# Softmax row maxima turned on VectorE in 32x32 blocks, weight halves and turned outputs on other engines

## The chip, the cores and the metric

The kernel runs on one core of a Trainium2 chip. The metric is the device time of one execution in microseconds; the kernel before takes 1446.76 us (median of 3 runs, 1446.25 to 1447.71).

## The reference

An attention layer is gated by a mixture-of-experts layer, on x of 2048 tokens by 128:

```
xn = layernorm(x)
q, k, v = split(xn @ w_qkv.T)                 # 16 heads of 64
q = q*cos + rotate_half(q)*sin + fenc         # k the same
attn = softmax(q k^T / 8)                     # 2048 x 2048 for each head
s = (attn v) @ w_out.T + b_out
g = silu(routed + shared experts(xn))
out = x + s * g
```

Roughly the first 205 us of the kernel are the expert layer (the gate); all the rest is attention, which is what the change touches.

## The kernel before, in words

**Numbers.** Every factor is kept as a high half and a low half in fp16 (`qk_hi`, `qk_lo`; `w_hi`, `w_lo`; `ph`, `pl`), and products are sums over halves. The exponential needs each query's maximum over all 2048 keys first, so the scores are computed twice: once coarsely for the maximum (the item "max"), once fully. The negated maximum goes in as two more rows of the contraction: rows 64 and 65 of `qm2` hold its high and low half, against a constant 32768 in `km2`.

**Tiling.** Two heads form a pair; there are 8 pairs. A head has 4 units, each 512 queries, so a pair has 8 units (0 to 7; the code counts a pair from unit 1 to unit 8, and unit 8 is unit 0 of the next pair). A unit has 8 steps, each of two 128-key tiles. `U` is the unit, `s` the step in it, `sl` the step in the head, `L` the step in the pair.

**A step.** TensorE computes the two score tiles of step L+3 (`scores`, lines 566 and 567, first tile 1, then tile 0), with a max item after each (line 402, 512 keys for 128 queries). Then it multiplies step L's probabilities with v (24 small matmuls, lines 590 to 593), and between these does one or two other items. ScalarE takes the exponential into `ph` (725), then again in fp32, for GpSimd into `pf` (733) or for VectorE back into PSUM (736). GpSimd and VectorE subtract to get `pl` (1095, 972). VectorE reduces each max item to one column (866). Every engine works through a fixed order, and semaphores join them.

**Items.** `items` (line 80) is the shared list of side work of each step, and every engine walks it. A max item of unit U+2 stands in two slots of each step from s = `MAX_AT` on. "turn_max" at s = 2 turns the finished maxima of unit U+1. The head's next projection comes in four items "proj" at sl 0, 2, 6, 8, thus at steps 0, 2 and 6 of units 0 and 4 and at step 0 of units 1 and 5. "v" comes at sl 15, 17, 21, 23. "turn_o" and "out_proj" (units 5 to 8, at s = 4 and 6) turn a normalised output and multiply it with `w_out`. An item gets one of three banks `ps_a`; TensorE may write it when the item three places before has been read (`aux_before`, semaphore `aux_free`, line 393).

**The maxima.** `combine_max` (967) reduces 128x16 partial maxima into `max_n`. TensorE turns them by a matmul with the identity (406) into 4x128. VectorE makes the high and low half (873, 875) into `max_r`, and two DMAs of the sync engine SP (321) put them into the rows of `qm2`. TensorE waits for them before the first score tile of the unit (558), which is at step 5 of the unit before, as the scores run three steps ahead.

**The projection.** VectorE turns the item with cosine and sine (881, 883; before that it waits at 880 for the low part of chunk c-2). SP swaps rows by four DMAs (314, `swap`). GpSimd adds (1086, 1088, `rope_add`, at sl 3, 5, 9, 11), ScalarE makes the high half (669), GpSimd the low one (1062, `low_part`, two steps after its sum), and SP moves the result into `qm1`, `km1`, `qm2`, `km2` (304, 306) in units 1 and 5. In the sync engine's program the waits and DMAs stand in the order of `items`: at step 2 of units 0 and 4 first the rows of maxima, then the swap.

**The weights.** `split_weights` (855, 857) makes the halves of the next head's weights on VectorE at sl 27, thus at step 3 of units 3 and 7.

Of the kernel before, what the change touches and what calls it, by code (L numbers as in the profile page):

```python
# [7 lines left out]
F32 = mybir.dt.float32  # L8
# [41 lines left out]
MAX_AT = 2  # L50
# [51 lines left out]
THIRD = {"v": 2, "turn_max": 5, "proj": 3, "turn_o": 3, "out_proj": 4}  # L102
# [9 lines left out]

PRE = head_items() + max_items(0) + [("turn_max", 0)] + max_items(1)[:2 * (STEPS - MAX_AT)]
FIRST = PRE.index(("turn_max", 0)) + 4


def program(nc, x, w_head, wqkv_all, wf, bf, four, cos, sin, w_out, b_out, rw, rb, w1, b1, w2, b2, sb2,
            expand, eye, out):
    ctx = ExitStack()
    with ctx:  # L120
# [83 lines left out]
        max_n = sb("max_n", [P, 2, P], F32)  # L204
        max_r = sb("max_r", [QT, 2, 2, P], F16)
# [36 lines left out]
        w_loaded, w_high, w_split = sem("w_loaded"), sem("w_high"), sem("w_split")  # L242
        wo_loaded = sem("wo_loaded")
        aux_ready, aux_free = sem("aux_ready"), sem("aux_free")
# [4 lines left out]
        max_ready, max_high, max_rows = sem("max_ready"), sem("max_high"), sem("max_rows")  # L249
# [28 lines left out]
        def _(sp):  # L278
# [29 lines left out]
            def swap(c, consumed):  # L308

                sp.wait_ge(aux_free, consumed)  # L310
                for h in range(2):
                    for odd in range(2):
                        to, of = h * DH + (1 - odd) * DH // 2, h * DH + odd
                        sp.dma_start(swapped[to:to + DH // 2, c % 2, :], turn2[of:h * DH + DH:2, c % 2, :]).then_inc(swap_done[c % 2], DMA)

            def max_row(U, consumed):

                a, qc = (U // NQ) % 2, U % NQ
                sp.wait_ge(aux_free, consumed)
                for part in range(2):  # L320
                    sp.dma_start(qm2[a][DH + part:DH + part + 1, qc * QC:(qc + 1) * QC]
                                 .rearrange("o (t q) -> o t q", t=QT),
                                 max_r[:, U % 2, part, :]).then_inc(max_rows, DMA)

            def unit(U, g, k, last):
                qc, hd = U % NQ, U // NQ
                a = hd % 2
                if U == 1:
                    sp.wait_ge(aux_ready, k)
                    sp.dma_start(wo_sb[:], w_out[g]).then_inc(wo_loaded, DMA)  # L330
                for s in range(STEPS):
# [6 lines left out]
                    if qc == 1 and s == MAX_AT and not (last and a == 1):  # L338
# [19 lines left out]
            k = 0  # L358
            for it in PRE:
                k += 1  # L360
                if it[0] == "turn_max":
                    max_row(0, k)
# [15 lines left out]
        def _(pe):  # L378
# [7 lines left out]
            def aux(it, k, g, hn, wo_count, turned):  # L386
# [4 lines left out]
                if k >= 2:  # L391

                    pe.wait_ge(aux_free, aux_before(k))
# [9 lines left out]
                elif kind == "turn_max":  # L403
                    U = it[1]
                    pe.wait_ge(max_ready, U + 1 + UNITS * g)
                    last = mm(dst[:, 0:P], max_n[:, U % 2, :], eye_sb[:], start=True, stop=True)
# [6 lines left out]
                elif kind == "v":  # L413
                    for i in range(VT):
                        t = slice((VT * it[1] + i) * P, (VT * it[1] + i + 1) * P)
                        last = mm3(dst[:, i * DH:(i + 1) * DH], xh16[:, t], xl16[:, t], w_hi[:, P:], w_lo[:, P:])
                elif kind == "turn_o":
                    pe.wait_ge(o_ready, NQ + it[1] + 1 + UNITS * g)
                    for i in range(QT):
                        last = nc.tensor.transpose(dst[:, i * P:(i + 1) * P], o_sb[:, QT * it[1] + i, :], eye_sb[:])  # L420
                else:
                    pe.wait_ge(aux_free, turned)
# [128 lines left out]
            def scores(L, i, g):  # L551
# [14 lines left out]
                mm(dst, km1[a][:, kt], qm1[a][:, q], start=True, stop=False)  # L566
                last = mm(dst, km2[a][0:DH + 2, kt], qm2[a][0:DH + 2, q], start=False, stop=True)  # L567
# [70 lines left out]
        def _(act):  # L638
# [98 lines left out]

            def take_sums(U, g):
# [4 lines left out]
            def unit(U, g, last):  # L743
                for s in range(STEPS):
# [5 lines left out]
                    elif sums:  # L750
                        sums()
                    sl = STEPS * (U % NQ) + s
                    if sl - 1 in ADD_AT and not (last and U // NQ == 1):
                        high_part(ADD_AT.index(sl - 1), U // NQ + 1 + 2 * g, False)

            for L in range(LEAD):
                exp_step(L, 0)
            unit(0, 0, False)
            for g in range(PAIRS - 1):
                for U in range(1, UNITS + 1):  # L760
                    unit(U, g, False)
            for U in range(1, UNITS):
                unit(U, PAIRS - 1, True)
# [3 lines left out]
        def _(dve):  # L767
# [84 lines left out]
            def split_weights(hn):  # L852

                dve.wait_ge(w_loaded, DMA * (hn + 1))
                V.tensor_scalar(w_hi[:], w_in[:], wmax[:, 3:4], None, ALU.mult).then_inc(w_high, 1)
                dve.wait_ge(w_high, hn + 1)
# [3 lines left out]
            def aux(it, k, g, hn, first, vpar):  # L860
                kind = it[0]
                src = aux_bank(k)
                dve.wait_ge(aux_ready, k + 1)
# [3 lines left out]
                elif kind == "turn_max":  # L867
                    U = it[1]
                    if not (isinstance(g, int) and U + UNITS * g < 2):

                        dve.wait_ge(max_rows, 2 * DMA * (U - 1) + 2 * DMA * UNITS * g)
                    src = src[0:QT, 0:P]
# [18 lines left out]
                elif kind == "turn_o":  # L891
                    V.tensor_copy(ot_sb[:], src).then_inc(aux_free, 1)
                else:
# [50 lines left out]
            split_weights(0)  # L944
# [20 lines left out]
            def combine_max(U, g, k):  # L965
                dve.wait_ge(aux_free, k)
                V.tensor_reduce(max_n[:, U % 2, 0:QT], max_p[:, U % 2, :, :], AX.X, ALU.max, negate=True).then_inc(max_ready, 1)
# [36 lines left out]
            def finish(c, k):  # L1004

                dve.wait_ge(ld_again, DMA)
                dve.wait_ge(aux_free, k)
# [7 lines left out]
            for k in range(4, len(PRE)):  # L1015
                aux(PRE[k], k, 0, 0, True, 0)
                if PRE[k] == ("v", NV - 1):
                    V.memset(s_acc[:], 0.0)
                    link(V.memset(max_n[:], 0.0))
                if PRE[k] == ("max", 0, QT - 1, KC - 1):  # L1020
                    combine_max(0, 0, k + 1)
                if k == FIRST + 5:
                    low_probs(0, 0)
            low_probs(1, 0)
            split_weights(1)
# [16 lines left out]
        def _(pool):  # L1042
# [53 lines left out]

            def normalise(U, g):
# [7 lines left out]
            def unit(U, g, k, last):  # L1105
# [3 lines left out]
                for s in range(STEPS):  # L1109
# [15 lines left out]
            k = len(PRE)  # L1125
            for L in range(LEAD - 1):
# [63 lines left out]
```

## Time and profile before

| | |
|---|---|
| median of 3 runs | 1446.76 us |
| the profiled execution | 1445.59 us, its span 1443.8 us |
| PE (TensorE matmul) busy | 1366.8 us, 95% |
| DVE (VectorE) busy | 1292.4 us, 90% |
| ACT (ScalarE) busy | 1147.9 us, 80% |
| POOL (GpSimd) busy | 1106.9 us, 77% |
| mean granted TensorE clock | 0.980 of full speed |
| chain that ended last | PE 63%, DVE 22%, POOL 5%, issue 4%, ACT 3%, DMA 2% |

The span runs from the first to the last instruction of the profiled execution; the time beside it holds what lies around it. PE is a matmul, PEld its weight load, and "busy" is time with an instruction running. Matmuls overlap, so a busy PE is not PE at its peak. In the rows below, `<-` between tiles reads "written from", and `<-` before an engine names what ended the wait.

### The profile page before, as it was taken

How to read it: one execution, taken by the hardware profiler on the slowest of the kernel's cores; microseconds unless marked ns; L12 is line 12 of the kernel's file. 1: busy time of each engine (PE TensorE's matmuls, PEld its weight loads, DVE VectorE, ACT ScalarE, POOL GpSimd, SP SyncE). 2: the span in 40 equal slices, each digit the busy share in tenths (PEclk: the TensorE clock that was granted, in tenths of full speed). 3: DMA queues.
4: the chain of work that ended last, by engine and by line, in shares of the span. 5: the costliest groups of instructions: out<-in, count | busy, mean ns of one | idle time of the engine just before them, and what ended most of it. 6: DMA issues, size and time to landing. Idle time of an engine off the chain costs nothing.

```text
span 1443.8 us, 42094 instructions
## 1 busy us (share of the span) xinstructions
PE 1366.8 (95%) x17520; PEld 901.5 (62%) x17520; DVE 1292.4 (90%) x2324; ACT 1147.9 (80%) x1784; POOL 1106.9 (77%) x978
## 2 busy tenths in 40 slices
PE   7879968999999999999999999999999999999997
PEld 5658733666666666666665666566666666666665
DVE  6859878999999999999999999999999999999894
ACT  3724314988899888988898889888988899888986
POOL 2657753979697978888788879787979797969766
PEclk9989977999999999999999999999999999999998
DMA  7000020202030302020121212120202030303101
GB/s 248 3 0 1 15 62 15 65 16 63 9 70 9 68 7 61 21 59 21 36 45 31 48 26 56 24 56 17 65 17 63 11 70 10 70 4 67 39 2 30
DMA packets 45902, 57.94 MB, mean 40 GB/s; under 512 B 10960, under 2 KB 30064, under 8 KB 44912
## 3 DMA queue, kind: packets, MB, share of 16 engines
q1 hardware_dynamic: 45712, 55.25, 16.2%
q8 instruction: 138, 2.26, 0.7%
q14 instruction: 52, 0.43, 0.1%
HBM read 12.09 MB, written 1.05 MB: 9 GB/s over the span
## 4 chain that ended last, share of the span: by engine, by line
PE 63%; DVE 22%; POOL 5%; issue 4%; ACT 3%; DMA 2%; SPq 1%; DVEq 0%
PE ps_s L566 11%; PE ps_s L567 11%; PE ps_a L402 10%; DVE max_p L866 8%; PE ps_o L592 6%; PE ps_o L593 6%; PE ps_o L590 6%; DVE pl L972 3%; DVE turn L881 2%; DVE turn L883 2%; PE ps_a L425 2%; POOL pl L1095 2%; ACT ph L725 2%; DMA swapped<-turn 1%; DVE w_lo L857 1%
## 5 line engine op out<-in xcount | busy, mean ns | idle before, releaser
L1095 POOL TENSOR_TENSOR pl<-pf,ph 128x512 f16<-128x512 f32 x640 | 732.2, 1160 | 231.4 <-ACT pf L733 229.8
L866 DVE TENSOR_REDUCE max_p<-ps_a 128x1 f32<-128x512 f32 x1024 | 685.8, 682 | 52.8 <-PE ps_a L402 42.2
L725 ACT ACTIVATE ph<-ps_s 128x1024 f16<-128x1024 f32 x512 | 526.8, 1029 | 128.0 <-PE ps_s L567 123.9
L592 PE MATMUL ps_o<-v,ph 128*128 128x64 f16 x4096 | 448.6, 193 | 0.0
L590 PE MATMUL ps_o<-v,ph 128*128 128x65 f16 x4096 | 448.0, 192 | 0.6 <-POOL pl L1095 0.5
L593 PE MATMUL ps_o<-v,pl 128*128 128x65 f16 x4096 | 446.8, 192 | 0.0
L590 PEld LDWEIGHTS ps_o<-v,ph 128*128 128x128 f16 x4096 | 379.8, 96 | 67.7 <-ACT o_raw L741 0.6
L592 PEld LDWEIGHTS ps_o<-v,ph 128*128 128x128 f16 x4096 | 375.9, 96 | 69.7
L566 PE MATMUL ps_s<-qm,km 128*128 128x512 f16 x1024 | 388.8, 380 | 25.1 <-DVE pl L972 23.2
L402 PE MATMUL ps_a<-km,qm 128*128 128x512 f16 x1024 | 392.5, 385 | 5.6 <-DMA km<-qk_hi 3.7
L567 PE MATMUL ps_s<-qm,km 66*128 66x512 f16 x1024 | 390.3, 381 | 0.0
L593 PEld LDWEIGHTS ps_o<-v,pl 128*128 128x128 f16 x4096 | 377.2, 98 | 0.0
L733 ACT ACTIVATE pf<-ps_s 128x512 f32<-128x512 f32 x640 | 369.6, 602 | 0.0
L972 DVE TENSOR_TENSOR pl<-ps_s,ph 128x512 f16<-128x512 f32 x384 | 260.8, 679 | 8.4 <-ACT ps_s L736 3.6
L736 ACT ACTIVATE ps_s<-ps_s 128x512 f32<-128x512 f32 x384 | 235.6, 613 | 0.0
L402 PEld LDWEIGHTS ps_a<-km,qm 128*128 128x128 f16 x1024 | 101.1, 99 | 143.5 <-DVE max_p L866 13.3
L566 PEld LDWEIGHTS ps_s<-qm,km 128*128 128x128 f16 x1024 | 99.4, 97 | 115.9 <-DVE pl L972 64.0
L1049 POOL TENSOR_TENSOR hid_lo<-hid,hid_hi 128x512 fp32r<-128x512 f32 x80 | 107.8, 1356 | 50.0 <-DVE hid_hi L915 34.0
L567 PEld LDWEIGHTS ps_s<-qm,km 66*128 66x128 f16 x1024 | 99.0, 97 | 50.4 <-issue 0.8
L676 ACT ACTIVATE hid<-ps_h,b_sb 128x512 f32<-128x512 f32 x80 | 54.8, 688 | 76.7 <-PE ps_h L384 74.4
L1086 POOL TENSOR_TENSOR swapped<-swapped,fenc 128x512 f32<-128x512 f32 x60 | 76.2, 1270 | 6.1 <-DMA swapped<-turn 6.0
L1088 POOL TENSOR_TENSOR turn<-turn,swapped 128x512 f32<-128x512 f32 x60 | 76.1, 1268 | 4.7
(149 smaller groups left out, 1489.8 us busy)
## 6 DMA issues: line engine op xcount, KB each, us to landing
swapped<-turn SPq DMA_DIRECT2D x256, 64.0 KB, 2.1
qm<-qk_hi SPq DMA_DIRECT2D x30, 128.0 KB, 2.4
km<-qk_hi SPq DMA_DIRECT2D x30, 128.0 KB, 2.4
qm<-qk_hi SPq DMA_DIRECT2D x60, 64.0 KB, 2.0
km<-qk_hi SPq DMA_DIRECT2D x60, 64.0 KB, 2.0
w_sb<-w SPq DMA_DIRECT2D x2, 1280.0 KB, 7.2
qm<-max_r SPq DMA_DIRECT2D x128, 1.0 KB
qm<-qk_lo SPq DMA_DIRECT2D x15, 128.0 KB, 2.4
```

Source lines behind the costliest of these rows:

```text
L402: last = mm(dst, qm1[a][:, q0:q0 + P], km1[a][:, kc * 512:(kc + 1) * 512], start=True, stop=True)
L566: mm(dst, km1[a][:, kt], qm1[a][:, q], start=True, stop=False)
L567: last = mm(dst, km2[a][0:DH + 2, kt], qm2[a][0:DH + 2, q], start=False, stop=True)
L590: mm(dst[:, 0:OW], ph[:, L % 4, c], v_sb[a][:, kt, 0:OW], start=(kt == 0 and qt == 0), stop=False, skip_group_check=True)
L592: mm(dst[:, 0:DH], ph[:, L % 4, c], v_sb[a][:, kt, VW - DH:VW], start=False, stop=False, skip_group_check=True)
L593: last = mm(dst[:, 0:OW], pl[:, L % 4, c], v_sb[a][:, kt, 0:OW], start=False, stop=(kt == NT - 1), skip_group_check=True)
L725: nc.scalar.activation(ph[:, L % 4, :].rearrange("p (i q) -> p i q", i=2), ps_s[:, L % 2, :, :], ACT.Exp, scale=SCALE)\
L733: nc.scalar.activation(pf[:, n % PF, :], ps_s[:, L % 2, i, :], ACT.Exp, scale=SCALE).then_inc(exp_pool, 1)
L736: nc.scalar.activation(ps_s[:, L % 2, 0, :], ps_s[:, L % 2, 0, :], ACT.Exp, scale=SCALE).then_inc(exp_dve, 1)
L866: V.tensor_reduce(max_p[:, U % 2, qt, kc:kc + 1], src, AX.X, ALU.max).then_inc(aux_free, 1)
L972: V.tensor_tensor(pl[:, L % 4, 0:QC], ps_s[:, L % 2, 0, :], ph[:, L % 4, 0:QC], ALU.subtract).then_inc(pl_dve, 1)
L1095: G.tensor_tensor(pl[:, L % 4, c], pf[:, n % PF, :], ph[:, L % 4, c], ALU.subtract).then_inc(pl_pool, 1)
```

## The change

- `MAX_AT` goes from 2 to 1: the max items and `combine_max` come one step earlier.
- The item "turn_max" is gone from `items`, and with it the two fp32 matmuls (406) and the lines 873 and 875. In its place GpSimd's `split_max` scales the 128x4 maxima and writes both halves into `max_h`, at s = 1. VectorE's `turn_max` turns `max_h` in 32x32 blocks into `max_r`, at the end of its step 2. Four DMAs of SP in place of two put the rows into `qm2`. SP now does this at the start of its step 2, ahead of the swap of that step.
- TensorE's wait for the rows stands after the first matmul of the score tile (566) and before the second (567).
- `split_weights` stays on VectorE for the first head only. Afterwards ScalarE makes the high half (`high_weights`, sl 27) by two activations, and GpSimd the low half (`low_weights`, sl 28).
- The item "turn_o" is copied out of PSUM by ScalarE (`copy_turned`) and counted by a semaphore of its own, `ot_copied`. `on_dve(k)` is the number of the first k items that VectorE still frees.

```diff
-MAX_AT = 2
+MAX_AT = 1
...
-    if s == MAX_AT and not (last and U + 1 >= UNITS):
-        out.append(("turn_max", U + 1))
...
-PRE = head_items() + max_items(0) + [("turn_max", 0)] + max_items(1)[:2 * (STEPS - MAX_AT)]
-FIRST = PRE.index(("turn_max", 0)) + 4
+PRE = head_items() + max_items(0) + max_items(1)[:2 * (STEPS - MAX_AT)]
+FIRST = PRE.index(("max", 1, 0, 0)) + 3
...
-            def max_row(U, consumed):
+            def max_row(U, g):
 
                 a, qc = (U // NQ) % 2, U % NQ
-                sp.wait_ge(aux_free, consumed)
-                for part in range(2):
-                    sp.dma_start(qm2[a][DH + part:DH + part + 1, qc * QC:(qc + 1) * QC]
-                                 .rearrange("o (t q) -> o t q", t=QT),
-                                 max_r[:, U % 2, part, :]).then_inc(max_rows, DMA)
+                sp.wait_ge(max_turned, U + 1 + UNITS * g)
+                rows = qm2[a][DH:DH + 2, qc * QC:(qc + 1) * QC].rearrange("o (t b q) -> o t b q", t=QT, b=4)
+                for b in range(4):
+                    sp.dma_start(rows[:, :, b, :], max_r[32 * b:32 * b + 2 * QT, U % 2, :]).then_inc(max_rows, DMA)
...
                 for s in range(STEPS):
+                    if s == MAX_AT + 1 and not (last and U + 1 >= UNITS):
+                        max_row(U + 1, g)
                     for it in items(U, s, last):
                         k += 1
-                        if it[0] == "turn_max":
-                            max_row(it[1], k)
-                        elif it[0] == "proj":
+                        if it[0] == "proj":
                             swap(it[1], k)
...
-                    pe.wait_ge(aux_free, aux_before(k))
+                    pe.wait_ge(aux_free, on_dve(aux_before(k)))
+                    if ORDER[aux_before(k) - 1][0] == "turn_o":
+                        pe.wait_ge(ot_copied, TURNED[aux_before(k)])
...
-                    pe.wait_ge(max_rows, 2 * DMA * (U + 1) + 2 * DMA * UNITS * g)
...
                 mm(dst, km1[a][:, kt], qm1[a][:, q], start=True, stop=False)
+                if L % STEPS == 0 and i == 1:
+                    pe.wait_ge(max_rows, 4 * DMA * (U + 1) + 4 * DMA * UNITS * g)
                 last = mm(dst, km2[a][0:DH + 2, kt], qm2[a][0:DH + 2, q], start=False, stop=True)
...
+            def high_weights(hn):
+                act.wait_ge(w_loaded, DMA * (hn + 1))
+                act.wait_ge(v_high, NV * hn)
+                nc.scalar.activation(w_in[:], w_in[:], ACT.Identity, scale=wmax[:, 3:4]).then_inc(w_scaled, 1)
+                act.wait_ge(w_scaled, hn)
+                nc.scalar.activation(w_hi[:], w_in[:], ACT.Copy).then_inc(w_high, 1)
...
+            def copy_turned(k):
+
+                act.wait_ge(aux_ready, k + 1)
+                nc.scalar.activation(ot_sb[:], aux_bank(k), ACT.Copy).then_inc(ot_copied, 1)
...
-                elif kind == "turn_max":
...
-                    V.tensor_scalar(max_r[:, U % 2, 0, :], src, 1 / MAX_UNIT, None, ALU.mult).then_inc(max_high, 1)
-                    dve.wait_ge(max_high, U + 1 + UNITS * g)
-                    V.scalar_tensor_tensor(out=max_r[:, U % 2, 1, :], in0=src, scalar=1 / MAX_UNIT, in1=max_r[:, U % 2, 0, :],
-                                           op0=ALU.mult, op1=ALU.subtract).then_inc(aux_free, 1)
...
-                elif kind == "turn_o":
-                    V.tensor_copy(ot_sb[:], src).then_inc(aux_free, 1)
...
+            def turn_max(U, g):
+                dve.wait_ge(max_low, U + 1 + UNITS * g)
+                if not (isinstance(g, int) and U + UNITS * g < 2):
+                    dve.wait_ge(max_rows, 4 * DMA * (U - 1) + 4 * DMA * UNITS * g)
+                V.transpose(max_r[:, U % 2, :], max_h[:, U % 2, :]).then_inc(max_turned, 1)
...
+                    if s == MAX_AT + 1 and not (last and U + 1 >= UNITS):
+                        turn_max(U + 1, g)
                     if s == 1 and not (isinstance(g, int) and U + UNITS * g == 0):
                         take_rec(U, g)
-                    if sl == SPLIT_AT and not last:
-                        split_weights(hn + 1)
...
+            def low_weights(hn):
+                pool.wait_ge(w_high, hn + 1)
+                G.tensor_tensor(w_lo[:], w_in[:], w_hi[:], ALU.subtract).then_inc(w_split, 1)
+
+            def split_max(U, g):
+                pool.wait_ge(max_ready, U + 1 + UNITS * g)
+                high, low = max_h[:, U % 2, 0:QT], max_h[:, U % 2, QT:2 * QT]
+                G.tensor_scalar(max_s[:, U % 2, :], max_n[:, U % 2, :], 1 / MAX_UNIT, None, ALU.mult).then_inc(max_scaled, 1)
+                pool.wait_ge(max_scaled, U + 1 + UNITS * g)
+                G.tensor_copy(high, max_s[:, U % 2, :]).then_inc(max_high, 1)
+                pool.wait_ge(max_high, U + 1 + UNITS * g)
+                G.tensor_tensor(low, max_s[:, U % 2, :], high, ALU.subtract).then_inc(max_low, 1)
...
+                    if s == MAX_AT and not (last and U + 1 >= UNITS):
+                        split_max(U + 1, g)
+                    if sl == SPLIT_AT + 1 and not last:
+                        low_weights(hn + 1)
```

## Rows read from the trace of the kernel before

**Rows 1.** Busy time in a stretch: us, then each engine's, TensorE's clock, DMA.

```profile
400.00:1400.00 1000.00, 983.06 (x14005) 637.97 (x14004) 935.39 (x1670) 886.77 (x1387) 819.33 (x740) 1.00 0.17 39
```

**Rows 2.** Groups by line, 400:1400: busy us, mean ns, idle before them.

```profile
L1095 POOL TENSOR_TENSOR pl<-pf,ph 128x512 f16<-128x512 f32 x533 | 608.6, 1158 | 170.8 <-ACT pf L733 169.4
L406 PE MATMUL ps_a<-eye_sb,max_n 128*128 128x128 f32 x106 | 24.6, 314 | 0.0
L1101 POOL TENSOR_TENSOR o_sb<-o_raw,o_rec 128x256 f32<-128x256 f32 x53 | 32.5, 613 | 0.0
L892 DVE COPY ot_sb<-ps_a 128x512 f32<-128x512 f32 x26 | 17.5, 673 | 0.0
L857 DVE SCALAR_TENSOR_TENSOR w_lo<-w_in,wmax,w_hi 128x192 f16<-128x192 f32 x12 | 14.9, 1239 | 0.4
L875 DVE SCALAR_TENSOR_TENSOR max_r<-ps_a,max_r 4x128 f16<-4x128 f32 x53 | 14.8, 278 | 1.8
L855 DVE TENSOR_SCALAR w_hi<-w_in,wmax 128x192 f16<-128x192 f32 x12 | 10.3, 856 | 0.0
```

**Rows 3.** Who waited for whom, 400:1400: us in total, times, longest.

```profile
PEld ps_s L566 <- DVE pl L972: 46.3, 76, 1.1
DVE turn L881 <- POOL qk_lo L1062: 11.2, 13, 1.7
```

**Rows 4.** Order of time, unit 0: start us, us, engine, line, tiles, idle before.

```profile
547.42 1.29 SPq L321 DMA_DIRECT2D qm<-max_r  x2
548.76 1.78 SPq L314 DMA_DIRECT2D swapped<-turn  x3
547.98 0.73 DVE L883 SCALAR_TENSOR_TENSOR turn<-ps_a,rope_scale,sin_sb 128x512 f32<-128x512 f32 x1
552.04 0.38 PE L567 MATMUL ps_s<-qm,km 66*128 66x512 f16 x1
553.32 1.28 POOL L1086 TENSOR_TENSOR swapped<-swapped,fenc 128x512 f32<-128x512 f32 x1
557.16 0.75 DVE L881 SCALAR_TENSOR_TENSOR turn<-ps_a,rope_scale,cos_sb 128x512 f32<-128x512 f32 x1 [0.57 <-POOL qk_lo L1062]
```

**Rows 5.** The same view, units 1, 2, 4 and 6: ends of T, starts of P.

```profile
568.08 0.28 DVE L875 SCALAR_TENSOR_TENSOR max_r<-ps_a,max_r 4x128 f16<-4x128 f32 x1
571.29 0.38 PE L567 MATMUL ps_s<-qm,km 66*128 66x512 f16 x1
584.88 0.28 DVE L875 SCALAR_TENSOR_TENSOR max_r<-ps_a,max_r 4x128 f16<-4x128 f32 x1
588.53 0.38 PE L567 MATMUL ps_s<-qm,km 66*128 66x512 f16 x1
621.51 0.73 DVE L883 SCALAR_TENSOR_TENSOR turn<-ps_a,rope_scale,sin_sb 128x512 f32<-128x512 f32 x1
625.10 0.38 PE L567 MATMUL ps_s<-qm,km 66*128 66x512 f16 x1
659.24 0.28 DVE L875 SCALAR_TENSOR_TENSOR max_r<-ps_a,max_r 4x128 f16<-4x128 f32 x1
663.36 0.38 PE L567 MATMUL ps_s<-qm,km 66*128 66x512 f16 x1
```

**Rows 6.** The same view, TensorE, where a score matmul stood still.

```profile
606.98 0.39 PE L566 MATMUL ps_s<-qm,km 128*128 128x512 f16 x1 [0.62 <-DVE pl L972]
633.34 0.39 PE L566 MATMUL ps_s<-qm,km 128*128 128x512 f16 x1 [0.81 <-DVE pl L972]
```

**Rows 7.** The same view, GpSimd's second rope sum in unit 1.

```profile
565.12 1.27 POOL L1088 TENSOR_TENSOR turn<-turn,swapped 128x512 f32<-128x512 f32 x1
```

**Rows 8.** The same view, the first row of the prologue.

```profile
225.76 1.36 SPq L321 DMA_DIRECT2D qm<-max_r  x2
228.27 0.59 PE L566 MATMUL ps_s<-qm,km 128*128 128x512 f16 x1 [1.27 <-DMA qm<-max_r]
```

**Rows 9.** The page's DMA issues: count, KB each, us to landing.

```profile
swapped<-turn SPq DMA_DIRECT2D x256, 64.0 KB, 2.1
```

More of the change, by code:

```diff
@@ L98, in items @@
     return out
-THIRD = {"v": 2, "turn_max": 5, "proj": 3, "turn_o": 3, "out_proj": 4}
+THIRD = {"v": 2, "proj": 3, "turn_o": 3, "out_proj": 4}
 def head_items():
@@ L110, in max_items, with order, on_dve @@
     return [("max", U, i // KC, i % KC) for i in range(QT * KC)]
-PRE = head_items() + max_items(0) + [("turn_max", 0)] + max_items(1)[:2 * (STEPS - MAX_AT)]
-FIRST = PRE.index(("turn_max", 0)) + 4
+PRE = head_items() + max_items(0) + max_items(1)[:2 * (STEPS - MAX_AT)]
+FIRST = PRE.index(("max", 1, 0, 0)) + 3
+def order():
+    out = list(PRE)
+    for s in range(STEPS):
+        out += items(0, s, False)
+    for g in range(PAIRS):
+        for U in range(1, UNITS + (g < PAIRS - 1)):
+            for s in range(STEPS):
+                out += items(U, s, g == PAIRS - 1)
+    return out + [("turn_o", NQ - 1), ("out_proj", NQ - 1)]
+ORDER = order()
+TURNED = [0]
+for _item in ORDER:
+    TURNED.append(TURNED[-1] + (_item[0] == "turn_o"))
+def on_dve(k):
+    return k - TURNED[k]
 def program(nc, x, w_head, wqkv_all, wf, bf, four, cos, sin, w_out, b_out, rw, rb, w1, b1, w2, b2, sb2,
@@ L203, in program @@
         max_p = sb("max_p", [P, 2, QT, KC], F32)
-        max_n = sb("max_n", [P, 2, P], F32)
-        max_r = sb("max_r", [QT, 2, 2, P], F16)
+        max_n = sb("max_n", [P, 2, QT], F32)
+        max_s = sb("max_s", [P, 2, QT], F32)
+        max_h = sb("max_h", [P, 2, 32], F16)
+        max_r = sb("max_r", [P, 2, 32], F16)
         o_raw = sb("o_raw", [P, 2, QT, OW], F32)
@@ L331, in unit @@
                 for s in range(STEPS):
+                    if s == MAX_AT + 1 and not (last and U + 1 >= UNITS):
+                        max_row(U + 1, g)
                     for it in items(U, s, last):
                         k += 1
-                        if it[0] == "turn_max":
-                            max_row(it[1], k)
-                        elif it[0] == "proj":
+                        if it[0] == "proj":
                             swap(it[1], k)
-                    if qc == 1 and s == MAX_AT and not (last and a == 1):
+                    if qc == 1 and s == MAX_AT + 1 and not (last and a == 1):
                         for part, (first, end) in enumerate(((0, 2), (2, 3), (3, 4))):
@@ L357, in _ @@
             sp.dma_start(w_in[:], w_head[1]).then_inc(w_loaded, DMA)
[L358 to L362, printed above, removed]
+            max_row(0, 0)
+            k = len(PRE)
             k = unit(0, 0, k, False)
@@ L421, in aux @@
                 else:
-                    pe.wait_ge(aux_free, turned)
+                    pe.wait_ge(ot_copied, TURNED[turned])
                     pe.wait_ge(wo_loaded, wo_count)
@@ L741, in take_sums, with unit @@
                 nc.scalar.activation(o_raw[:, (U - 1) % 2, :, :], ps_o[:, :, 0:OW], ACT.Copy).then_inc(acc_copied, 1)
-            def unit(U, g, last):
+            def copy_turned(k):
+                act.wait_ge(aux_ready, k + 1)
+                nc.scalar.activation(ot_sb[:], aux_bank(k), ACT.Copy).then_inc(ot_copied, 1)
+            def unit(U, g, k, last):
                 for s in range(STEPS):
@@ L751, in unit @@
                         sums()
+                    for it in items(U, s, last):
+                        if it[0] == "turn_o":
+                            copy_turned(k)
+                        k += 1
                     sl = STEPS * (U % NQ) + s
@@ L754, in unit @@
                         high_part(ADD_AT.index(sl - 1), U // NQ + 1 + 2 * g, False)
+                    if sl == SPLIT_AT and not last:
+                        high_weights(U // NQ + 2 + 2 * g)
+                return k
+            high_weights(1)
             for L in range(LEAD):
                 exp_step(L, 0)
-            unit(0, 0, False)
+            k = len(PRE)
+            k = unit(0, 0, k, False)
             for g in range(PAIRS - 1):
                 for U in range(1, UNITS + 1):
-                    unit(U, g, False)
+                    k = unit(U, g, k, False)
             for U in range(1, UNITS):
-                unit(U, PAIRS - 1, True)
+                k = unit(U, PAIRS - 1, k, True)
+            copy_turned(k)
         @block.vector
@@ L850, in _, with split_weights @@
                 V.tensor_tensor(cw[E:, t], ps_h[E:, c % 2, 1, :], cw[E:, t].bitcast(F32), ALU.subtract).then_inc(cw_ready, 1)
-            def split_weights(hn):
-                dve.wait_ge(w_loaded, DMA * (hn + 1))
+            def split_weights():
+                dve.wait_ge(w_loaded, DMA)
                 V.tensor_scalar(w_hi[:], w_in[:], wmax[:, 3:4], None, ALU.mult).then_inc(w_high, 1)
-                dve.wait_ge(w_high, hn + 1)
+                dve.wait_ge(w_high, 1)
                 V.scalar_tensor_tensor(out=w_lo[:], in0=w_in[:], scalar=wmax[:, 3:4], in1=w_hi[:],
@@ L862, in aux @@
                 src = aux_bank(k)
+                if kind == "turn_o":
+                    return
                 dve.wait_ge(aux_ready, k + 1)
@@ L965, in combine_max @@
             def combine_max(U, g, k):
[L966 to L967 removed]
+                dve.wait_ge(aux_free, on_dve(k))
+                V.tensor_reduce(max_n[:, U % 2, :], max_p[:, U % 2, :, :], AX.X, ALU.max, negate=True).then_inc(max_ready, 1)
+            def turn_max(U, g):
[3 more added lines that the diff above has]
+                V.transpose(max_r[:, U % 2, :], max_h[:, U % 2, :]).then_inc(max_turned, 1)
             def low_probs(L, g):
@@ L1018, in _ @@
                     V.memset(s_acc[:], 0.0)
-                    link(V.memset(max_n[:], 0.0))
+                    link(V.memset(max_h[:], 0.0))
                 if PRE[k] == ("max", 0, QT - 1, KC - 1):
                     combine_max(0, 0, k + 1)
+                if PRE[k] == ("max", 1, 0, 0):
+                    turn_max(0, 0)
                 if k == FIRST + 5:
@@ L1125, in _ @@
             k = len(PRE)
+            split_max(0, 0)
+            low_weights(1)
             for L in range(LEAD - 1):
```

24 lines of the change are left out of this document (8 added, 16 removed).

## The prediction

> **What bounds the kernel now.** I read first the busy time of the engines in the steady part [rows 1]: of 1000 us TensorE is busy 983, VectorE 935, ScalarE 887, GpSimd 819. TensorE is the bound on average, but four engines lie within 17%, so the order of the waits decides. Then the groups by line [rows 2] and who waited for whom [rows 3]: TensorE's score matmuls wait for VectorE's subtraction (46.3 us before their weight loads), and VectorE waits 11.2 us for GpSimd's low part before it turns a projection. Last the order of time. I cut each unit (8 steps, 17 to 21 us) at two points. T is the end of VectorE's step 2, where today the last row of maxima is ready. P is the start of the second matmul (line 567) of the first score tile of step 5, the first that needs the row in `qm2`. B is T to P; A is P to the next T. A+B is a unit.
>
> B is read from pairs of rows: unit 0 548.71 to 552.04, 3.3 us [rows 4]; unit 1 568.36 to 571.29, 2.9; unit 2 585.16 to 588.53, 3.4; unit 4 622.24 to 625.10, 2.9; unit 6 659.52 to 663.36, 3.8 [rows 5]. Unit 3 has unit 2's shape (no projection at step 2, no turned output at step 4): 3.4. Unit 7 has unit 6's: 3.8. Unit 5 lies between units 1 and 6: 3.4.
>
> **The change, part by part.**
> *What leaves TensorE.* `turn_max` is two passes of fp32, 314 ns each as the profile models them [rows 2]; as they overlap, I take 0.3 us a unit, 19 us over 63 units. It helps only where TensorE is the bound.
>
> *What leaves VectorE.* Lines 873 and 875, the latter 278 ns, the former its like, together 0.5 us with overlap, in every unit, just ahead of T. The copy of turned outputs, 673 ns, half the units. The weight halves, 856+1239 ns = 2.1 us a head, which today leave a stall of 0.6 to 0.8 us before a score matmul at the end of step 5 of unit 3 [rows 6] and, I take it, 0.5 in unit 7. Comes: one 32x32 turn of 128x32 fp16. No row shows it; it lies between nothing and the 278 ns of line 875, the nearest small VectorE row [rows 2]. That one reads PSUM, this one a 32-column tile of SBUF, so I take half of it, 0.15.
>
> *What goes to GpSimd and ScalarE.* Three dependent small operations a unit on GpSimd. The cheapest row with compute is 613 ns for 256 columns, a 512-column one takes 1158 [rows 2]; straight down to 4 columns that leaves about 0.1 each, so 0.3 to 1.8 us; I take 0.6. They run behind step 1. In unit 1 GpSimd ends its rope sums at 566.39 [rows 7], so the halves are ready at 567.0 and the turn could start at 567.8: hidden, with 0.8 us to spare; at 1.8 us it is 0.4 late. ScalarE gets the 512-column copy (at most VectorE's 0.67) and two 192-column operations a head (from 0 to VectorE's 0.86 and 1.24). It idles 11% [rows 1], so most is hidden; cover gone, some 0.3 us in four units a pair. I count 0 and keep the ends (0 to +9 us).
> *The maxima one step earlier* (`MAX_AT` 1) move no work; they give the halves on GpSimd a step. In unit 1 the 18 moves for the next head now stand on SP behind four rows: 18x0.64 = 11.5 us from T+2.75, landing by T+16.4 at the latest of all; unit 2's maxima need the third part's four moves only, at about T+14.5, and ask for them at its step 2, about T+15.5. Hidden by 1 us; with that gone TensorE waits the rest once a head. I count 0.
>
> *The rows, the heart of it.* Today two DMAs of 4x128; now four, one for each 32-partition block. SP's queue issues them in turn: two of today's take 1.29 to 1.36 us, three of the swap 1.78 [rows 4, 8]; I take 0.64 apart. In the prologue the queue's only work is the two rows: issue starts at 225.76, the second at about 226.4, TensorE's scores start at 228.27, when the DMA has landed [rows 8]: 1.85 us from the last issue. New B = turn 0.15 + semaphore 0.03 + three further issues 3x0.64 + 1.85 = 3.95 us, in every unit, from a T that is 0.5 us earlier. Moving the wait one matmul later (0.2 us) is already in P. Bounds: 3.7 (no cost for the turn, issues at 0.57) to 4.3 (turn 0.28, issues at 0.7).
> So B grows by 0.6 (unit 0), 1.0, 0.5, 0.5, 1.0, 0.5, 0.1, 0.1: 4.3 us a pair of heads. TensorE stands there: behind the waiting matmul are all its scores, so ScalarE, GpSimd and VectorE run dry behind it.
> A falls by the 0.5 of the removed pair in each unit, as VectorE's step 2 ends it: -4.0. In units 3 and 7 the weight halves' stall also goes: -1.3. The freed copy of the turned output lies where TensorE is already held, worth 0.
> The Trainium skill says (SBUF — State Buffer, SBUF: two separate sides) that VectorE and GpSimd share a port pair as an exclusive lock, for VectorE operations in a two-port mode or with two SBUF inputs. The trace agrees: the two weight operations of 192 columns take 856 and 1239 ns where a 512-column copy from PSUM takes 673. Their whole 2.1 us leaves by either reading, so the sum stays.
>
> *SP's queue, the second path.* At step 2 of units 0 and 4 the projection's swap stands on SP behind the rows. Today the rows go out while the projection is still being turned: their issues, begun at 547.42, are over at 548.71, just when VectorE's L883 ends, and the swap starts at 548.76 [rows 4]. Now the row waits for a turn that VectorE does after L883, four issues follow (2.6 us), and the swap lands that much later. From T: 0.2 + 2.56 + three spacings 1.9 + 2.1 to landing [rows 9] = 6.75 us, against GpSimd's arrival at its rope sum 4.6 us after T today (553.32) [rows 4]. GpSimd thus waits about 2.1 us, with all behind it: L1088, the low part L1062, which VectorE's turn at step 6 awaits (557.16, already 0.57 idle for it) [rows 4]. That turn moves from T+8.45 to T+10.6. Today the same tail already stops a score matmul of unit 5 for 0.81 us and more at 633.34 [rows 6]. Measured from P (which slips by 0.6 or 1.0 against T), VectorE is 1.5 us later in unit 0 and 1.0 us in unit 4, and it is packed from there to the next T: A +2.5 a pair.
>
> **Sum.** A pair: +4.3 - 4.0 - 1.3 + 2.5 = +1.5 us. Pairs with all of it: 8 less the missing preparation in the last, 7.5: +11 us. Prologue: the first row comes about 0.7 us later, two more maxima (1.3) stand in for the weight halves (1.0): +1; the tail has one copy on ScalarE instead of VectorE: 0. The profiled execution took 1445.6 us (span 1443.8): 1456.6 to 1457.6. The median of the three runs is 1446.8, 1.2 us above it, so I say 1457 us.
>
> **The rivals.**
> (1) *The rows don't bind and the saved work counts: faster.* For it: TensorE is 98% busy [rows 1] and loses 19 us of work; VectorE loses 5%; a stall that lets the queues drain also removes waits elsewhere. It decides if B is really about 3.4 us, so if SP issues tiny DMAs in 0.45 us. Time: 1446.8 - 19 = 1428, and less if the 46.3 us of waits for the subtraction [rows 3] shrink too. Against: the two-row issue of today is just such a tiny DMA and costs 0.64.
> (2) *The two cancel.* New B at its lower bound, 3.75: 0.2 us x 8 x 7.5 = 12 us less: 1445, no change.
> (3) *GpSimd or the turn is late: slower than I say.* If the three operations take 1.8 us or the turn waits for a GpSimd operation, T slips. A 512-column subtraction takes 1158 ns [rows 2]; a mean wait of half, 0.55 us, in half the units: 0.55x4x7.5 = +17, 1474. The Trainium skill (same page and section) makes this the case for a turn that takes a two-port mode, as an fp16 SBUF to SBUF operation might; no row here shows whether it does. The turn comes at a time when GpSimd is nearly always busy.
> (4) *The change isn't what it says*: rows not first on SP, or the maxima not a step ahead. The diff has both; I give it nothing.
>
> **How the numbers follow.** The forecast 0.54, rival 1 0.22, rival 2 0.12, rival 3 0.12. The forecast's own range comes from B (3.7 to 4.3: -15 to +20 us), ScalarE (0 to +9) and the swap path (2.5 a pair, 1.5 to 3.5: -8 to +8), together, as not all stand at their ends at once, about 1444 to 1471. The range for 8 in 10 reaches to the near part of rival 1 and to rival 3: 1434 to 1473. A difference under 0.2% (2.9 us) can't be told from none; slower: most of the forecast, rival 3, little of rival 2: 0.66; same 0.11; faster 0.23.
>
> **What would show it.** In the new trace: no matmuls on `max_n`; the turn takes 0.1 to 0.2 us; four row issues 0.64 apart; in every unit TensorE idles before line 567 of the first score tile, released by the DMA `qm<-max_r`, 0.1 to 1 us (mean 0.5, some 30 us in all); GpSimd's rope sum waits for `swapped<-turn` by 1 to 2 us once a head; the wait of the turn `turn<-ps_a` for `qk_lo` grows from 11 to near 30 us; no stall in units 3 and 7 at step 5; VectorE's share falls from 93.5% to about 87%. I am wrong if that matmul never waits (then rival 1), if the spacing of issues is under 0.5 us, or if the swap's landing isn't later than today against GpSimd's arrival.

## The result and the profile after

The changed kernel takes 1481.42 us (median of 4 runs, 1478.86 to 1483.56) against 1447.24 us of the kernel before (4 runs): a ratio of 1.0238, 95% interval 1.0217 to 1.026. It is 34 us slower, where the forecast said 10 slower, and outside the range. The profiled execution took 1482.6 us, its span 1480.7.

The stretch 400 to 1400 us, engine by engine (us busy of PE, PEld, DVE, ACT, POOL, then the granted clock, the DMA share and GB/s), answers to [rows 1]:

```profile
400.00:1400.00 1000.00, 953.97 (x13469) 610.66 (x13468) 859.64 (x1525) 877.12 (x1391) 838.22 (x894) 0.99 0.17 38
```

TensorE's matmuls in it fell from 14005 to 13469. 106 of these 536 are the removed turns (L406 in [rows 2]); for the rest, the same work takes longer. The mean granted clock, 1.00 before, is 0.99. VectorE fell to 86.0%, as forecast (87%), without bringing anything.

The new and moved operations (line, operation, tiles, shape, count, then busy us, mean ns and idle before), which answer to [rows 2]:

```profile
L772 ACT ACTIVATE ot_sb<-ps_a 128x512 f32<-128x512 f32 x25 | 15.4, 615 | 0.0
L1142 POOL TENSOR_SCALAR max_s<-max_n 128x4 f32<-128x4 f32 x52 | 11.4, 220 | 3.6 <-DVE max_n L998 3.6
L1004 DVE STREAM_TRANSPOSE max_r<-max_h 128x32 f16<-128x32 f16 x52 | 10.5, 202 | 0.0
L1146 POOL TENSOR_TENSOR max_h<-max_s,max_h 128x4 f16<-128x4 f32 x52 | 10.5, 202 | 4.5
L1144 POOL CAST max_h<-max_s 128x4 f16<-128x4 f32 x52 | 9.7, 186 | 3.5
L1137 POOL TENSOR_TENSOR w_lo<-w_in,w_hi 128x192 f16<-128x192 f32 x12 | 6.5, 545 | 0.0
```

The turn takes 0.20 us, and VectorE is never idle before it in this stretch: GpSimd's three small operations (0.22, 0.19, 0.20 us) are done in time.

Who waited for whom in the same stretch (us in total, times, longest), which answers to [rows 3]:

```profile
DVE turn L914 <- POOL qk_lo L1100: 34.3, 13, 3.7
POOL swapped L1124 <- DMA swapped<-turn: 33.3, 17, 3.6
PEld ps_s L583 <- DVE pl L1009: 31.6, 48, 1.1
PE ps_a L424 <- DVE turn L916: 22.8, 13, 3.0
PEld ps_s L586 <- DMA qm<-max_r: 21.6, 35, 1.3
PE ps_s L586 <- DMA qm<-max_r: 10.5, 21, 1.0
```

A row of PEld is the wait of a weight load, which can lie beside a running matmul; a row of PE is time in which the matmuls themselves stood still. The first row was 11.2 us. The fourth was 1.7: TensorE's max item wants the bank that VectorE's late turn of the projection holds. It is twice as dear as the matmuls' wait for the rows of maxima (last row).

The chain of waits through unit 4 shows how they hang together (start us, us, what):

```profile
636.58 0.66 DVE turn L916
637.24 0.13 DVE max_r L1004
637.38 0.67 SPq L346
638.09 0.66 SPq L346
638.79 0.60 SPq L346
639.44 0.61 SPq L346
640.09 0.52 SPq L338
...
641.92 2.09 DMA swapped<-turn
644.01 0.07 issue
644.07 1.28 POOL swapped L1124
645.35 0.07 issue
645.42 1.26 POOL turn L1126
646.68 1.12 POOL qk_lo L1100
647.90 0.75 DVE turn L914
648.65 0.66 DVE turn L916
649.31 0.60 DVE max_p L909
649.91 0.61 DVE pl L1009
650.56 0.39 PE ps_s L583
```

The turn stands behind the projection (L916), four issues of rows take 2.7 us, and only then goes the swap (L338). GpSimd has been waiting for it, and does its two rope sums before the low part of the chunk before (L1100), for which VectorE's next turn (L914) waits. In [rows 4] that turn started 8.45 us after T; here T, the end of VectorE's step 2 ahead of its 32x32 turn, is 637.24, and it starts at 647.90, T+10.7.

TensorE then runs at half its clock. Consecutive windows of the same unit, columns as in the first fence:

```profile
647.60:651.00 3.40, 1.43 (x11) 0.42 (x8) 3.10 (x5) 1.91 (x4) 3.40 (x4) 1.00 0.09 19
651.00:654.40 3.40, 3.40 (x31) 2.16 (x30) 2.90 (x6) 2.00 (x3) 2.85 (x4) 0.53 0.25 58
654.40:658.00 3.60, 3.60 (x51) 2.15 (x49) 3.46 (x8) 2.48 (x4) 3.37 (x6) 0.97 0.28 63
```

In the first TensorE is busy 1.43 of 3.40 us, as it waits; in the second it has work all the time and the granted clock is 0.53, thus mostly its level of 1.2 GHz: 31 matmuls, where the next window, of 3.60 us, holds 51. Nine such falls stand between 260 and 1400 us, 30.6 us in all, and none in the same stretch of the kernel before.

### The profile page after: what moved, and what is told of

The parts are those of the page before. It is cut to its first block, busy times and chain, and to the rows that moved or that the text cites. A ratio compares the mean times of both kernels' runs of the same rounds, so it can differ in the third digit from the quotient of the medians.

```text
span 1480.7 us, 42042 instructions
## 1 busy us (share of the span) xinstructions
PE 1370.7 (93%) x17392; PEld 894.6 (60%) x17392; DVE 1225.0 (83%) x2198; ACT 1172.3 (79%) x1846; POOL 1149.9 (78%) x1185
## 4 chain that ended last, share of the span: by engine, by line
PE 50%; DVE 19%; SPq 9%; ACT 6%; DMA 6%; issue 5%; POOL 5%; POOLq 0%; DVEq 0%
PE ps_s L586 9%; PE ps_s L583 8%; PE ps_a L424 8%; DVE max_p L909 6%; SPq L346 5%; PE ps_o L612 4%; PE ps_o L611 4%; PE ps_o L609 4%; DVE pl L1009 3%; ACT ph L744 3%; DVE turn L914 3%; DMA swapped<-turn 3%; DVE turn L916 3%; SPq L338 2%; ACT pf L752 2%
## 5 line engine op out<-in xcount | busy, mean ns | idle before, releaser
L1087 POOL TENSOR_TENSOR hid_lo<-hid,hid_hi 128x512 fp32r<-128x512 f32 x80 | 107.7, 1355 | 53.2 <-DVE hid_hi L946 36.9
L914 DVE SCALAR_TENSOR_TENSOR turn<-ps_a,rope_scale,cos_sb 128x512 f32<-128x512 f32 x64 | 47.7, 745 | 43.8 <-POOL qk_lo L1100 38.8
```

## The experiments

Each ran beside the kernel before on the same chip; a ratio is to that, with its 95% interval.

### turn_early: VectorE's turn ahead of the projection

In the changed kernel `turn_max` moves from the end of VectorE's step 2 to behind the second maximum of that step, so that it stands ahead of L914 and L916. Four DMAs and everything else stay.

```diff
+                        if n == 1 and s == MAX_AT + 1 and not (last and U + 1 >= UNITS):
+                            turn_max(U + 1, g)
...
-                    if s == MAX_AT + 1 and not (last and U + 1 >= UNITS):
+                    if len(work) < 2 and s == MAX_AT + 1 and not (last and U + 1 >= UNITS):
                         turn_max(U + 1, g)
```

> The changed kernel, but VectorE makes its 32x32 turn after the second maximum of step 2, ahead of the projection's two turns (so 1.35 us earlier in units 0 and 4, unmoved elsewhere). Theory S (the projection's swap stands behind the rows on SP and that path, from T to VectorE's turn at step 6, is what lengthens units 0 and 4): 1.35 us less in each of them, 2.7 a pair, about 20 us: 1461. Theory R (only the score matmul that waits for the rows costs; the trace shows it 0.4 and 0.9 us in units 0 and 4): 1.3 a pair, 10 us: 1471. Theory X (the work given to ScalarE and GpSimd is what costs): no change, 1481.

1455.36 us, ratio 1.0053 (1.0037 to 1.0069): 26 us less than the changed kernel for one VectorE operation of 0.2 us placed earlier. Waits, 400 to 1400 us:

```profile
DVE turn L914 <- POOL qk_lo L1102: 23.0, 13, 3.0
POOL swapped L1126 <- DMA swapped<-turn: 16.7, 17, 2.2
PEld ps_s L586 <- DMA qm<-max_r: 13.0, 27, 1.3
PE ps_s L586 <- DMA qm<-max_r: 4.4, 9, 1.0
```

The wait for the swap is halved (33.3 to 16.7 us), and so, and more, is the matmuls' wait for the rows (10.5 to 4.4 us); half-clock stretches are two in place of nine. It is 6 us faster than the 1461 of theory S.

### swap_first: the swap ahead of the rows on SP

```diff
-                    if s == MAX_AT + 1 and not (last and U + 1 >= UNITS):
-                        max_row(U + 1, g)
                     for it in items(U, s, last):
...
                             swap(it[1], k)
+                    if s == MAX_AT + 1 and not (last and U + 1 >= UNITS):
+                        max_row(U + 1, g)
```

> The changed kernel with SP's order at step 2 reversed: first the projection's swap, then the rows. Theory S alone: the swap lands as early as before the change, 2.7 us sooner in units 0 and 4, some 33 us a kernel less: 1448. Theory R alone: the rows come 2.5 us later in the same units and TensorE waits for them there, 2.5x2x7.5 = 38 us more: 1519. Both together (my theory): the score matmul of step 5 stands until T+6.4, which by itself puts VectorE's turn at step 6 at T+10.9, as late as now: 1480 to 1490. Theory X: 1481.

1489.06 us, ratio 1.0283 (1.0258 to 1.0309), within the 1480 to 1490 expected of both theories together. The queue's time goes to whoever stands second:

```profile
PEld ps_s L586 <- DMA qm<-max_r: 52.6, 36, 3.6
PE ps_s L586 <- DMA qm<-max_r: 41.6, 22, 3.3
POOL swapped L1124 <- DMA swapped<-turn: 3.5, 7, 0.8
```

The swap's wait is nearly gone, the matmuls' wait for the rows is four times as long, and so are the falls of the clock (47.6 us at half clock). The queue's order alone is no cure.

### before_rest and before_rows4: the two halves of the change on the kernel before

before_rest has the weight halves on ScalarE and GpSimd and ScalarE's copy of turned outputs, while the maxima are turned by TensorE as before. before_rows4 is the kernel before with each of its two row DMAs cut in two:

```diff
-                for part in range(2):
+                for part, half in ((0, 0), (0, 1), (1, 0), (1, 1)):
...
-                                 .rearrange("o (t q) -> o t q", t=QT),
-                                 max_r[:, U % 2, part, :]).then_inc(max_rows, DMA)
+                                 .rearrange("o (t q) -> o t q", t=QT)[:, 2 * half:2 * half + 2, :],
+                                 max_r[2 * half:2 * half + 2, U % 2, part, :]).then_inc(max_rows, DMA)
...
```

> The kernel before with only the other two parts of the change: weight halves on ScalarE and GpSimd, turned outputs copied by ScalarE; the maxima are turned by TensorE and sent as before. My theory: the stall behind the weight halves in units 3 and 7 goes (1.3 us a pair), nothing else moves: 10 us less, 1437. Theory X: these parts cost, 1455 or more.

> The kernel before with each of its two row DMAs cut into halves, so four issues with the same data. Nothing else. Theory R+S: row ready 1.3 us later, at T+3.8: TensorE waits about 0.9 us in unit 1 and 0.4 in units 2, 3 and 5; the swap of units 0 and 4 starts 1.3 us later, of which 0.6 is slack: 0.7 in each. 3.5 us a pair, 26 us: 1473. If the number of issues isn't what counts: 1447 to 1450.

before_rest: 1437.25 us, ratio 0.9926 (0.9912 to 0.994), 11 us faster as expected; the last score step of unit 3 falls from 2.83 to 2.02 us, the stall of [rows 6]. before_rows4: 1476.62 us, ratio 1.0194 (1.0177 to 1.0211). Two more tiny DMAs a unit, with no new work on any engine, cost 28 us, through both paths:

```profile
DVE turn L881 <- POOL qk_lo L1062: 19.8, 13, 2.5
POOL swapped L1086 <- DMA swapped<-turn: 12.6, 17, 1.7
PE ps_s L566 <- DMA qm<-max_r: 7.0, 18, 1.0
```

### two_dma: the changed kernel with two row DMAs

Both DMAs read the first 32x32 block, so this kernel leaves out the right maxima; the exponentials' scale is cut to 1/1024, so that they stay finite. Order and bytes are as in the changed kernel.

```diff
-SCALE = DH ** -0.5
+SCALE = DH ** -0.5 * 2.0 ** -10
...
-                for b in range(4):
-                    sp.dma_start(rows[:, :, b, :], max_r[32 * b:32 * b + 2 * QT, U % 2, :]).then_inc(max_rows, DMA)
+                for part in range(2):
+                    sp.dma_start(qm2[a][DH + part:DH + part + 1, qc * QC:(qc + 1) * QC].rearrange("o (t b q) -> o t b q", t=QT, b=4),
+                                 max_r[QT * part:QT * part + QT, U % 2, :].unsqueeze(1).to_broadcast([QT, 4, 32])).then_inc(max_rows, DMA)
...
```

> The changed kernel with two row DMAs for four: both read one 32x32 block, so the rows hold wrong maxima, and the exponentials take their argument at 1/1024 so that they stay finite. Same order, same bytes. Theory of issues: B falls by 1.28 us and with it the wait of the score matmul (0.4 to 0.9, now none), the swap starts 1.28 us earlier in units 0 and 4: 0.42+0.74+0.19+0.21 less in units 0 to 3 and 1.3 in each of units 0 and 4: about 3.7 us a pair, 28 us less: 1453. If the cost is in the turn or its wait and not in the issues: 1481.

1446.67 us, ratio 0.9995 (0.9979 to 1.001): 35 us under the changed kernel, 6 under the expectation. No wait for rows is left between 400 and 1400 us, and the wait for the swap is 16.9 us in place of 33.3. As before_rows4 puts two issues on and this takes two off, at +28 and -35 us, the number of issues carries the loss, with the order of the engines as it is; the next run keeps the issues and changes that order.

### after_low_first: GpSimd's low part ahead of its rope sums

If the swap's delay does harm because it holds the low part, which doesn't need that swap, then exchanging the two on GpSimd takes the harm away.

```diff
-                    if prep and sl in ADD_AT:
-                        rope_add(ADD_AT.index(sl), hn)
                     if prep and sl - 2 in ADD_AT:
                         low_part(ADD_AT.index(sl - 2), hn)
+                    if prep and sl in ADD_AT:
+                        rope_add(ADD_AT.index(sl), hn)
```

> The changed kernel; on GpSimd, where a step has both, the low part of chunk c-1 now stands ahead of the rope sum of chunk c. So VectorE's turn at step 6 no longer waits for the late swap of the second projection. Theory S (the late swap costs through this one queue order): the stalls at the end of units 0 and 4 go, 4.60 to about 2.2 and 6.42 to about 2.8 us a step, 6 us a pair less some 1 us that other waits take: 35 to 40 us less, 1441 to 1447. If the stall came from anything else behind the rows (VectorE's backlog after step 2, the rows themselves): 1470 to 1481.

1445.98 us, ratio 0.9988 (0.9977 to 0.9999), within the expectation, 35 us under the changed kernel. Four issues a unit, the late turn and the late swap are all still there:

```profile
POOL swapped L1124 <- DMA swapped<-turn: 17.0, 16, 2.1
PE ps_s L586 <- DMA qm<-max_r: 10.5, 21, 1.1
ACT qk_hi L688 <- POOL turn L1126: 28.7, 26, 2.0
```

TensorE's wait for the rows is the same 10.5 us; VectorE's for the low part is gone, the last step of unit 0 fell from 4.70 to 2.02 us and the first of unit 5 from 6.50 to 2.93 (means of six pairs), and no half-clock stretch is left. One wait grew, from 12.5 to 28.7 us: the rope sums are now later, and ScalarE's high half waits for them.

### The exchange on other kernels, and only where it is needed

rest_low_first is before_rest, turn_early_low_first is turn_early, each with that exchange. Then the exchange at sl 5 alone, where the low part of chunk 0 meets the rope sum of chunk 1, on three kernels: turn_early_low5, rest_low5 (before_rest) and after_low5 (the changed kernel).

```diff
+                    if prep and sl == 5:
+                        low_part(0, hn)
                     if prep and sl in ADD_AT:
                         rope_add(ADD_AT.index(sl), hn)
-                    if prep and sl - 2 in ADD_AT:
+                    if prep and sl - 2 in ADD_AT and sl != 5:
                         low_part(ADD_AT.index(sl - 2), hn)
```

> The kernel with only the weight halves and the turned outputs moved (1437 us), plus the same order on GpSimd. Theory S: the stall of 1.3 us in unit 5's first step (3.96 for 2.68) and 0.3 in units 0 and 1 go, 1.2 us a pair: 9 us less, 1428. Else 1437.

> The changed kernel with VectorE's turn ahead of the projection's turns (1455 us), plus the same order on GpSimd. Theory S: the first step of unit 5 falls from 5.44 to about 2.9, unit 0's last from 3.27 to 2.2, in all 3.5 us a pair: 27 us less, 1428. What is then left over the 1437 of the kernel with the rest alone is the rows' wait (about 1 us a pair) against TensorE's saved matmuls. Else 1455.

> As turn_early_low_first, but the low part stands ahead of the rope sum at step 5 of units 0 and 4 only (chunk 0), and behind it again at step 3 of units 1 and 5. There the exchange made the third chunk's sum late, for which ScalarE's high part waits with all exponentials behind it (18.9 us in 1000, and first-tile waits of 2.3 and 2.2 us at step 4 of units 1 and 5). Theory S with this reading: unit 1 falls from 19.07 to about 17.9, unit 5 from 20.02 to 18.9: 2.3 us a pair, 17 us less: 1418. If the stall at step 4 has another cause: 1435.

> As rest_low_first, with the same restriction: unit 1 from 18.36 to 17.7, unit 5 from 19.53 to 19.2: 1 us a pair, 7 us less: 1426. So the turn on VectorE, with its issues out of the way, would be worth about 8 us against the turn on TensorE: 19 us of matmuls less what TensorE still waits for rows (10 us).

> The changed kernel with only GpSimd's order at step 5 of units 0 and 4 exchanged: late swap, rows and turn as in the change. Theory S: against after_low_first (1446) 2 us a pair less, 15 us: 1431. So the whole loss of the change (34 us) and more is in one queue order on GpSimd; what it still costs against turn_early_low5 is the rows' wait in units 0 and 4 (1.3 us a pair, 10 us).

| kernel | us | ratio (95%) | expected |
|---|---|---|---|
| rest_low_first | 1432.8 | 0.9899 (0.9882 to 0.9915) | 1428 |
| turn_early_low_first | 1435.34 | 0.9911 (0.9897 to 0.9925) | 1428 |
| turn_early_low5 | 1427.17 | 0.986 (0.9838 to 0.9882) | 1418 |
| rest_low5 | 1427.0 | 0.9853 (0.9834 to 0.9873) | 1426 |
| after_low5 | 1438.37 | 0.9934 (0.9913 to 0.9955) | 1431 |

The exchange helps all, by 4 us (rest_low_first) to 43 (after_low5). Where it was everywhere, ScalarE's wait for the rope sums ate part of it (18.9 us in turn_early_low_first, 5.3 in turn_early_low5), so sl 5 alone is better. The rows of turn_early_low5 and rest_low5 settle the use of the row change itself: with both faults mended it gives 1427.2, and TensorE's own turn of the maxima gives 1427.0. I had expected the row change to be 8 us ahead. It still has the wait for the rows, here the weight loads' (4.2 us for the matmuls):

```profile
PEld ps_s L586 <- DMA qm<-max_r: 13.4, 29, 1.1
```

Whether this wait alone cancels the matmuls that TensorE no longer does is open.

Both are 21 us (1.4 to 1.5%) faster than the kernel before and 54 us faster than the changed one. after_low5 lacks the early turn and is 11 us behind turn_early_low5.

The pairs also price the row change by itself. With GpSimd's old order it costs 44 us (1481.42 against 1437.25 of before_rest), with the exchange at sl 5 it costs 11 (1438.37 against 1427.0), and with the early turn as well nothing. So of the 43 us that the exchange is worth in the changed kernel, 10 it is worth without the row change too.

### two_queues_low5: half of the rows issued by ScalarE

turn_early_low5, with the DMAs of blocks 2 and 3 issued on ScalarE's queue at the start of its step 2.

```diff
-                for b in range(4):
-                    sp.dma_start(rows[:, :, b, :], max_r[32 * b:32 * b + 2 * QT, U % 2, :]).then_inc(max_rows, DMA)
+                for b in blocks:
+                    q.dma_start(rows[:, :, b, :], max_r[32 * b:32 * b + 2 * QT, U % 2, :]).then_inc(done, DMA)
...
+                    if s == MAX_AT + 1 and not (last and U + 1 >= UNITS):
+                        row_half[0](U + 1, g, act, (2, 3), max_rows_b)
...
```

> As turn_early_low5, with the rows of blocks 2 and 3 issued from ScalarE's queue behind its exponentials of step 2, those of blocks 0 and 1 from SP's. Theory of issues: rows ready 1.28 us earlier, the wait of the score matmul (about 10 us a kernel) gone, the swap 1.28 us earlier: 8 to 10 us less than turn_early_low5, about 1410, if an issue holds ScalarE as little as it holds a compute engine's pipeline; if it holds it 0.6 us as SP's does, 76 us more of ScalarE's time, most in its idle 12%, and 1418 to 1440.

1450.75 us, ratio 1.0026 (1.0014 to 1.0038), 24 us slower than without. Between 400 and 1400 us the waits for rows are gone, but ScalarE stands still for what it issues. In order of time (start us, us, engine, line, operation, idle before):

```profile
567.84 1.28 ACTq L348 DMA_DIRECT2D qm<-max_r  x2
569.16 0.63 ACT L693 ACTIVATE qk_hi<-turn 128x512 f16<-128x512 f32 x1 [1.22 <-issue]
```

And who waited for whom, 400 to 1400 us:

```profile
DVE pl L1018 <- ACT ps_s L760: 62.1, 87, 1.5
PEld ps_s L587 <- DVE pl L1018: 65.4, 113, 0.9
```

VectorE's wait for ScalarE's exponential rose from 12.2 us in turn_early_low5 to 62.1, and TensorE's for VectorE from 34.1 to 65.4. My expectation had 0.6 us an issue as its second case, which is what it takes, but let most of that fall into ScalarE's idle time (1418 to 1440); it did not.

## Why the prediction was right and wrong

**Right in size: B; its mechanism in five units of eight.** Measured T to P is 3.78 to 4.05 us by unit, where 3.95 was worked out; in the chain above issues stand 0.65 to 0.71 us apart. A pair of heads lost 4.5 us there (by unit 0.5, 1.1, 0.6, 0.4, 1.0, 0.5, 0.2, 0.2), against 4.3. But the prediction had TensorE wait for the rows in every unit, and it doesn't in units 5, 6 and 7. The first line is unit 4, the others units 5 and 6:

```profile
641.09 0.39 PE L586 MATMUL ps_s<-qm,km 66*128 66x512 f16 x1 [0.73 <-DMA qm<-max_r]
663.02 0.38 PE L586 MATMUL ps_s<-qm,km 66*128 66x512 f16 x1
681.40 0.38 PE L586 MATMUL ps_s<-qm,km 66*128 66x512 f16 x1
```

In the last two the matmul starts 0.21 us behind the one before it, as always; TensorE gets there 4.04 us after T by its own work, and that this is so near 3.95 is luck. In units 0 to 4 the matmul is 0.2 to 0.9 us late, 2.4 a pair, so TensorE's own stall at the rows comes to 19 us, not 30. The two terms that the trace of before didn't show, the turn (0.15 said, 0.20 measured) and GpSimd's three operations (0.6 said, 0.61 together), were good; rival 3 as it was put fell.

**Right: what comes back in A.** Units 2, 5 and 6 gave 0.49 to 0.51 each and unit 1 0.34 (0.5 said), units 3 and 7 1.20 and 0.92 (1.15 said on average); before_rest shows the weight halves and the copy as 11 us of gain by themselves, where the sum had 10 for the halves' stall and 0 for the copy.

**Wrong: the swap path, sized at +2.5 us a pair.** This is the step that failed. The mechanism was named, and its start was right: T to the turn of step 6 is 10.7 us at best and in unit 0 11.1 in the mean (10.6 said). But A of unit 0 became 2.0 us longer and that of unit 4 1.8, where the prediction's terms net to +1.0 and +0.5; in its own term, 4.8 us a pair where 2.5 was said. That is 2.3 us a pair, 17 us over 7.5 pairs, and most of the miss. B adds 0.2 a pair, A of units 1, 3 and 7 0.3, and the first exponential comes 2.3 us later, not 1. In sum a pair is 4.4 us longer: 33 us over 7.5 pairs plus 2.3 make 35, where the spans of the profiled executions differ by 36.9 and the medians by 34. The forecast's last step was off too: with the 1.2 us that it names between profile and median, its own terms give 1458 to 1459, not 1457. Rival 3's time, 1474, lay nearer than the forecast, but by another way.

More than half of what the term lacked goes with the clock. Unit 0 from T to T, in a pair with a fall of the clock and in one without:

```profile
715.90:739.50 23.60, 20.46 (x254) 12.44 (x251) 18.38 (x33) 17.18 (x28) 17.37 (x18) 0.93 0.17 38
873.40:894.80 21.40, 19.12 (x252) 11.66 (x249) 18.14 (x33) 17.22 (x28) 17.60 (x18) 1.00 0.18 41
```

Without it the unit is 1.8 us longer than before (19.65 to 21.4), and unit 4 too (19.0 to 20.85), close to the 1.6 and 1.5 that the prediction's B and A make together. With it comes another 2.1 us in unit 0 and about 1.3 in unit 4. Over the pairs the falls are worth some 1.7 us a pair, 13 us of the 24 missed. This is an estimate from pairs with and without. That the falls come from the stall is borne out in the main: the time at half clock between 260 and 1400 us is 0 in before and after_low_first, 30.6 us in the changed kernel and 47.6 in swap_first. It doesn't follow the waits in size: two_dma, with VectorE's wait for the low part as in turn_early (23.6 and 23.0 us), has 23.8 us at half clock and turn_early 6.8. No run held the clock and kept the stall, so the split of the cost between the two is not shown by an experiment.

The deeper fault was to look for the price of a late swap in VectorE's time only. The prediction wrote that GpSimd waits "with all behind it" and took that order as given; the low part behind the rope sums is the link that hands most of the delay to VectorE and TensorE. Taking it away is worth 35 us (after_low_first).

**The turn and GpSimd.** The turn took 199 to 211 ns in all its 64 cases, with GpSimd busy 84% of the stretch, so this trace shows no wait for GpSimd inside it. The Trainium skill says (SBUF — State Buffer, SBUF: two separate sides) that VectorE and GpSimd share a port pair as an exclusive lock; at the turn no such wait is seen.

## What to carry to other kernels

Before small transfers are cut finer, count the issues on the queue (0.65 to 0.71 us each in the chain above) and ask what stands behind them there; then follow the delay to the engine that executes in order, and see whether something that doesn't need the late data waits behind what does. Exchanging two operations on GpSimd gave 35 to 43 us back here, and 10 us in the kernel that turns its maxima as before (1437.25 to 1427.0). Moving a DMA issue to ScalarE's queue took its 0.64 us from ScalarE's compute.

## What the hardware showed unexpectedly

- Behind a stall of TensorE (busy 1.43 of 3.40 us in 647.6 to 651.0) the granted clock was 0.53 of full speed in 651.0 to 654.4, though TensorE had work all that time, at an estimated cost of 1.3 to 2.1 us more for each such stall. Two matmuls of 512 columns in it started 0.41 us apart (651.89 and 652.30), where at full clock 0.22 is seen (the starts at 633.34 and 633.56 of the kernel before, lines 566 and 567).
- An issue of a 0.5 KB DMA holds ScalarE about as long as SP: two took 1.28 us on ScalarE (two_queues_low5), and the first two of the chain on SP 1.41 us from start to start of the third (637.38 to 638.79).
